# Cross-attention and feed-forward on one core: who empties which PSUM bank, and the order of scores, transposes and P.V

### Which function is being tuned?

```python
# x: (2, 2048, 512), ctx: (2, 128, 512), 16 heads of 32, mask (2, 1, 2048, 128); all float32
q = heads(layernorm(x) @ Wq.T + bq);  k, v = heads(ctx @ Wk.T + bk), heads(ctx @ Wv.T + bv)
scores  = q @ k.T / sqrt(32);  scores = where(mask == 0, -1e9, scores)
out     = softmax(scores) @ v
x       = x + out @ Wo.T + bo
x       = x + relu(layernorm(x) @ W1 + b1) @ W2 + b2
```

### What was edited?

Projections leave the last slot of each head group; in that slot TensorE makes the scores of the group behind it, then transposes, then P.V. VectorE reads a group's scores in its first two slots. The q copies go from VectorE to ScalarE, and the high part of P.V's output from ScalarE to VectorE, so that one engine alone reads each bank's tile; the job semaphore is split in two. The statistics of x are taken a block ahead, those of the second block in the prologue, and the reloads of x are issued ahead of the first store.

```diff
 STEPS = {
-    0: [("q", 1, 0, 1)], 1: [("q", 1, 1, 4)], 2: [("q", 2, 0, 3)], 3: [("q", 2, 3, 4)],
-    4: [("o", 0, 0, 1)], 5: [("o", 0, 1, 4)], 6: [("q", 3, 0, 2)], 7: [("q", 3, 2, 3)],
-    8: [("q", 3, 3, 4)], 9: [("o", 1, 0, 2)], 10: [("o", 1, 2, 4)], 11: [("o", 2, 0, 2)],
-    12: [("o", 2, 2, 4)], 13: [("q0", 0, 0, 3)], 14: [("q0", 0, 3, 4), ("o", 3, 0, 2)], 15: [("o", 3, 2, 4)],
+    0: [("q", 1, 0, 3)], 1: [("q", 1, 3, 4), ("q", 2, 0, 2)], 2: [("q", 2, 2, 4)], 3: [],
+    4: [("o", 0, 0, 3)], 5: [("o", 0, 3, 4), ("q", 3, 0, 1)], 6: [("q", 3, 1, 4)], 7: [],
+    8: [("o", 1, 0, 3)], 9: [("o", 1, 3, 4), ("o", 2, 0, 1)], 10: [("o", 2, 1, 3)], 11: [],
+    12: [("o", 2, 3, 4), ("q0", 0, 0, 2)], 13: [("q0", 0, 2, 4), ("o", 3, 0, 1)], 14: [("o", 3, 1, 4)], 15: [],
 }
-X_SLOTS = {6: 0, 8: 1, 9: 2, 10: 3}
+X_SLOTS = {2: 0, 5: 1, 9: 2, 10: 3}
...
-STATS_SLOTS = {0: 0, 1: 1, 2: 2, 3: 3}
-RSTD_SLOT = 4
-APPLY_SLOTS = {5: 0, 7: 1, 8: 2, 9: 3}
-BIAS_SLOTS = {2: 0, 5: 1, 8: 2, 11: 3}
-
-READS = {0: (0, 1), 1: (2,), 2: (3,), 3: ()}
+STATS_SLOTS = {5: 0, 9: 1, 13: 2, 14: 3}
+RSTD_SLOT = 15
+APPLY_SLOTS = {1: 0, 3: 1, 6: 2, 7: 3}
+BIAS_SLOTS = {1: 0, 5: 1, 9: 2, 12: 3}
+
+READS = {0: (0, 1), 1: (2, 3), 2: (), 3: ()}
...
 for slot in range(UNITS):
-    if slot in PV_SLOTS:
-        RING.append(("pv", PV_SLOTS[slot] - (GROUPS if PV_SLOTS[slot] == GROUPS - 1 else 0)))
     RING.append(("turn", slot - LAG))
     if slot in X_SLOTS:
         RING.append(("x", X_SLOTS[slot]))
+    if slot in PV_SLOTS:
+        RING.append(("pv", PV_SLOTS[slot] - (GROUPS if PV_SLOTS[slot] == GROUPS - 1 else 0)))
...
             def attention(blk):
                 for u in range(UNITS):
                     c, j = divmod(u, 4)
-                    if j == 0:
-                        if blk.first and c == 1:
-                            pe.wait_ge(k_ready, GROUPS)
-                        scores(blk, c)
+                    if j == 3 and not (blk.last and c == GROUPS - 1):
+                        scores(blk, c + 1)
...
-                    if blk.first and u == LAG:
-                        pe.wait_ge(v_ready, B)
-                    if blk.pv(u):
-                        p_v(blk, PV_SLOTS[u], late_by=int(PV_SLOTS[u] == GROUPS - 1))
                     if not (blk.first and u < LAG):
                         turn(blk, u)
                     if u in X_SLOTS:
                         t = X_SLOTS[u]
+                        if blk.first and u == min(X_SLOTS):
+                            pe.wait_ge(v_ready, B)
                         x_turn(ring(blk, "x", t), t, blk.x_no(t) + 1)
+                    if blk.pv(u):
+                        late_by = int(PV_SLOTS[u] == GROUPS - 1)
+                        p_v(blk, PV_SLOTS[u], ring(blk, "pv", PV_SLOTS[u] - late_by * GROUPS), late_by)
...
@@ ScalarE
-                act.activation(oT_hi[:, of.batch, c, :], pv_bank(slot)[:, :], ACT.Copy).then_inc(oT_hi_done, 1)
+            def q_copy(job, src, c, units):
+
+                act.wait_ge(job_done, job + 1)
+                wait(act, scored, units)
+                act.activation(qT[:, c % 2, :], src[:, :], ACT.Identity, bias=bq_col[:, c:c + 1]).then_inc(q_out, 1)
...
                     exps(blk, u)
-                    if blk.pv(u):
-                        oT_out(blk, u)
+                    for kind, which, job, n in blk.jobs(u):
+                        if kind == "q":
+                            q_copy(job, JOB_BANK[n], which, blk.at(UNITS, TILES * (which - 1)))
+                        elif kind == "q0":
+                            q_copy(job, JOB_BANK[n], 0, blk.at(UNITS, TILES * (GROUPS - 1)))
                     if not (blk.first and u < LAG):
                         pT_out(blk, u)
...
@@ VectorE
-            def q_out(job, src, c, units):
-                dve.wait_ge(job_done, job + 1)
-                wait(dve, scored, units)
-                dve.tensor_scalar(qT[:, c % 2, :], src[:, :], bq_col[:, c:c + 1], None, ALU.add).then_inc(job_out, 1)
...
-            def oT_low(blk, slot):
+            def oT_both(blk, slot):
                 of, c = blk.pv(slot)
                 src = RING_BANK[RING.index(("pv", c - (GROUPS if c == GROUPS - 1 else 0))) % 2]
+                dve.wait_ge(pv_done, of.at(GROUPS, c + 1))
+                dve.tensor_copy(oT_hi[:, of.batch, c, :], src[:, :]).then_inc(oT_hi_done, 1)
                 dve.wait_ge(oT_hi_done, of.at(GROUPS, c + 1))
                 dve.tensor_tensor(oT_lo[:, of.batch, c, :], src[:, :],
                                   oT_hi[:, of.batch, c, :].bitcast(F32), ALU.subtract).then_inc(oT_ready, 1)
...
             k_out(2)
-            q_out(0, JOB_BANK[0], 0, 0)
+            for t in range(TILES):
+                count(t, 32)
+                mean(TILES + t, t)
```

More of the change, by code:

```diff
@@ L149, in x_no, with q_no, o_no, bank_free @@
         return self.at(TILES, TILES + t)
[L151 to L155, removed]
+    def q_no(self, c):
+        return self.at(GROUPS, c)
+    def o_no(self, t):
+        return self.at(TILES, t - TILES)
+    def bank_free(self, kind, which):
+        order = [x[:2] for x in self.jobs()]
+        n = order.index((kind, which))
+        done = order[:max(n - 1, 0)]
+        q_count = sum(k != "o" for k, _ in done) - (n == 0 and (self.first or self.prev().first))
+        o_count = sum(k == "o" for k, _ in done) - (n == 0 and not self.first and not self.prev().first)
+        return self.q_no(1) + q_count, self.o_no(0) + o_count
     def pv(self, slot):
@@ L295, in build @@
         inverted = sem("inverted")
-        job_out = sem("job_out")
+        q_out, o_out = sem("q_out"), sem("o_out")
         x_out = sem("x_out")
@@ L379, in store @@
                 def store(t):
-                    sp.wait_ge(job_out, blk.job("o", t) + 1)
+                    sp.wait_ge(o_out, blk.o_no(t) + 1)
                     sp.dma_start(x2_v[1 - b, blk.i - (1 - b), t], res[:, t, :]).then_inc(stored[t], 16)
@@ L400, in attention, with reload @@
                         load_chunk(m)
-                if not blk.first:
-                    store(0)
-                for t in range(TILES):
+                def reload(t):
                     sp.wait_ge(x_done, blk.x_no(t) + 1)
@@ L407, in attention @@
                     sp.dma_start(xn[:, t, :], src).then_inc(in_x[t], 16)
+                reload(0)
+                reload(1)
                 if not blk.first:
+                    store(0)
                     residual(0)
+                reload(2)
+                reload(3)
+                if not blk.first:
                     for t in range(1, TILES):
@@ L425, in _ @@
                     if t >= 0:
-                        sp.wait_ge(job_out, O_LAST + t + 1)
+                        sp.wait_ge(o_out, (NB - 1) * TILES + t + 1)
                         sp.dma_start(x2_v[B - 1, PAIRS - 1, t], res[:, t, :]).then_inc(stored[t], 16)
@@ L463, in three, with job_steps @@
                 return pe.matmul(out_ap, a_hi, b_hi, start=False, stop=stop)
-            def job_steps(job, dst, kind, which, k0, k1, blk=None):
-                if k0 == 0:
-                    wait(pe, job_out, job - 1)
+            def job_steps(dst, kind, which, k0, k1, blk=None):
                 tok = slice(which * P, (which + 1) * P)
@@ L505, in scores @@
                 wait(pe, maxed, blk.at(UNITS, TILES * c))
-                pe.wait_ge(job_out, blk.q_ready(c))
+                pe.wait_ge(q_out, blk.q_no(c) + 1)
+                batch = blk.batch if c < GROUPS else 1 - blk.batch
                 for t in range(TILES):
@@ L510, in scores @@
                         last = pe.matmul(S_BANK[j][:, t * KEYS:(t + 1) * KEYS], qT[own, c % 2, t * P:(t + 1) * P],
-                                         kT[own, c, blk.batch, :], start=True, stop=True)
+                                         kT[own, c % GROUPS, batch, :], start=True, stop=True)
                         if t == TILES - 1:
@@ L522, in turn, with p_v @@
                 last.then_inc(turned, 1)
-            def p_v(blk, c, late_by=0):
-                dst = ring(blk, "pv", c - late_by * GROUPS)
+            def p_v(blk, c, dst, late_by=0):
                 of = blk.prev() if late_by else blk
@@ L565, in _ @@
             pe.wait_ge(wq_split, 2)
-            job_steps(0, JOB_BANK[0], "q0", 0, 0, KC)
+            job_steps(JOB_BANK[0], "q0", 0, 0, KC)
             pe.wait_ge(k_ready, 2)
+            scores(blocks_first[0], 0)
             def attention(blk):
@@ L584, in attention @@
                             pe.wait_ge(x_out, blk.x_no(TILES - 1) + 1)
-                        job_steps(blk.job(kind, which), JOB_BANK[blk.bank(kind, which)], kind, which, k0, k1, blk)
+                        if k0 == 0:
+                            q_count, o_count = blk.bank_free(kind, which)
+                            wait(pe, q_out, q_count)
+                            wait(pe, o_out, o_count)
+                        job_steps(JOB_BANK[blk.bank(kind, which)], kind, which, k0, k1, blk)
```

(41 more changed lines are left out.)

### Where does the old version spend its time?

One profiled execution on the slowest core, in us unless ns is written; L12 is line 12 of the kernel. 1 busy time (PEld: TensorE's weight loads), 2 busy tenths in 40 slices (PEclk: granted clock), 3 DMA queues, 4 the chain that ended last, 5 costly groups with the idle time before them and its releaser, 6 DMA issues.

```text
span 1113.4 us, 18059 instructions
## 1 busy us (share of the span) xinstructions
PE 1070.2 (96%) x5988; PEld 850.5 (76%) x5988; DVE 520.6 (47%) x1833; ACT 392.1 (35%) x1348; POOL 332.8 (30%) x314
## 2 busy tenths in 40 slices
PE   8789999999999799999999999999999999999998
PEld 7456676666666578888888888888888888888887
DVE  6768778678787534342243233224224224323222
ACT  3678787788778611111111111111111111111110
POOL 2466556565586869510002002002002002000100
PEclk9999999999999999999999999999999999999999
DMA  9102132121422263030030012003003003002001
GB/s 331 29 21 86 58 106 67 59 95 58 143 95 87 76 189 114 1 114 1 1 102 12 0 38 75 0 3 110 0 0 113 0 0 113 0 0 75 1 1 38
DMA packets 46191, 67.09 MB, mean 60 GB/s; under 512 B 4272, under 2 KB 17072, under 8 KB 46128
## 3 DMA queue, kind: packets, MB, share of 16 engines
q1 hardware_dynamic: 45696, 66.34, 18.1%
q10 hardware_dynamic: 432, 0.01, 0.0%
HBM read 49.56 MB, written 16.78 MB: 60 GB/s over the span
## 4 chain that ended last, share of the span: by engine, by line
PE 72%; issue 9%; POOL 8%; DVE 6%; ACT 4%; DMA 1%; SPq 0%; POOLq 0%; DVEq 0%
PE bank L461 22%; PE bank L463 22%; PE bank L462 22%; POOL sc L961 5%; ACT sc L696 3%; DVE sc L862 2%; POOL res L948 1%; PE bank L510 1%; PE bank L489 1%; PE bank L531 1%; PE bank L521 1%; DMA wq_raw<-in_wqT 1%; ACT pT L689 1%; DVE xT_hi L768 1%; PE bank L539 1%
## 5 line engine op out<-in xcount | busy, mean ns | idle before, releaser
L737 ACT ACTIVATE h_raw<-bank,b_col 128x512 f32<-128x512 f32 x128 | 88.2, 690 | 592.7 <-PE bank L463 592.7
L892 DVE CAST h_hi<-h_raw 128x512 fp32r<-128x512 f32 x128 | 64.9, 507 | 457.0 <-ACT h_raw L737 457.0
L696 ACT ACTIVATE sc<-sc,neg_max 128x128 f32<-128x128 f32 x512 | 198.7, 391 | 78.0 <-DVE neg_max L862 76.2
L461 PE MATMUL bank<-w_chunk,h_lo 128*128 128x512 f32 x512 | 200.4, 391 | 0.0
L461 PE MATMUL bank<-xT_hi,w_chunk 128*128 128x512 f32 x512 | 199.4, 389 | 0.0
L463 PE MATMUL bank<-w_chunk,h_hi 128*128 128x512 f32 x512 | 199.3, 389 | 0.0
L463 PE MATMUL bank<-xT_hi,w_chunk 128*128 128x512 f32 x512 | 199.3, 389 | 0.0
L462 PE MATMUL bank<-w_chunk,h_hi 128*128 128x512 f32 x512 | 199.3, 389 | 0.0
L462 PE MATMUL bank<-xT_lo,w_chunk 128*128 128x512 f32 x512 | 199.2, 389 | 0.0
L961 POOL TENSOR_TENSOR sc<-sc,row_inv 128x512 f32<-128x512 f32 x128 | 137.8, 1079 | 148.9 <-DVE row_inv L851 148.9
L948 POOL TENSOR_TENSOR res<-res,b_row 128x512 f32<-128x512 f32 x32 | 45.3, 1448 | 411.1 <-DMA res<-x_between 411.1
(11 more groups left out here) (61 smaller groups left out, 1258.0 us busy)
## 6 DMA issues: line engine op xcount, KB each, us to landing
xn<-in_x SPq DMA_DIRECT2D x32, 256.0 KB, 2.7
res<-in_x SPq DMA_DIRECT2D x32, 256.0 KB, 2.7
x_between<-res SPq DMA_DIRECT2D x32, 256.0 KB, 2.1
w_stage<-in_w SPq DMA_DIRECT2D x32, 256.0 KB, 3.3
xn<-x_between SPq DMA_DIRECT2D x32, 256.0 KB, 2.6
res<-x_between SPq DMA_DIRECT2D x32, 256.0 KB, 3.4
out<-res SPq DMA_DIRECT2D x32, 256.0 KB, 2.2
mask_sb<-in_mask SPq DMA_DIRECT2D x8, 256.0 KB, 3.2
```

Source lines behind the costliest of these rows:

```text
L461: pe.matmul(out_ap, a_lo, b_hi, start=start, stop=False)
L696: last = act.activation(sc[:, n, t, :], sc[:, n, t, :], ACT.Exp, bias=neg_max[:, n, t:t + 1], scale=-1.0, accum_out=row_sum[:, n, t:t + 1])
L737: act.activation(h_raw[:, m % 2, :], UP_BANK[m % 2][:, :], ACT.Relu, bias=b1_col[:, m:m + 1]).then_inc(relued, 1)
L892: dve.tensor_copy(h_hi[:, m % 2, :], h_raw[:, m % 2, :]).then_inc(hi_done, 1)
```

### What were the times without the change?

| what | us |
|---|---|
| time, median of 3 runs (1117.56 to 1121.72) | 1121.26 |
| the profiled execution's own time | 1115.18 |
| its span | 1113.4 |
| PE busy in the span | 1070.2 |
| DVE busy | 520.6 |
| ACT busy | 392.1 |
| POOL busy | 332.8 |

### Faster or slower?

Change in run time: -1.2%.

The changed kernel takes 1106.7 us, the median of four runs (1106.12 to 1109.71), against 1121.38 us of the kernel before in the same comparison: a ratio of 0.9882, with a 95% interval from 0.9854 to 0.991, or 14.7 us by the medians. The forecast was 1112, between 1097 and 1123.

What follows compares the result with a forecast made beforehand. TensorE's own work nearly bounds attention, with 2 to 3 us idle a block hung on the P.V loop. Blocks give 5 to 6 us, edges some 3 less statistics: about 9, so 1112 us, 8 times in 10 between 1097 and 1123.

Steps and rivals of the forecast that it cites:

- the same sign: Whole kernel: faster by over 0.5% given 0.61, within 0.5% 0.25, slower 0.14.
- What bounds the kernel: Attention half: TensorE close to bound by its own work, busy 42.17 of 45 us in a middle block.
- a loop from one P.V to the next: Attention: P.V, scores, row maxima, three exponentials with transposes copied out, P.V; 10.45 us in the trace, forecast 9.9.
- a cost in the prologue: Prologue: the statistics of x take something off the some 3 us gained at the edges; no size given.
- its first part: From P.V to the first exponential: some 3.6 us instead of 4.1, with scores made before P.V.
- The length of a block: Attention block: about 11.9, 10.5, 10.5 and 10.5 us, 43.5 in sum; 0.8 us less, times seven, 5 to 6 us.
- the price of the q copies: Copies moved to ScalarE lengthen the loop about 0.65 us each: two in first group, one each in second and fourth.
- a wait behind one: First group: transposes of its last slot wait for the q copy just made, before P.V, another 0.65 us.
- The edges: Outside the seven block gains: some 3 us more gained, less what the statistics cost in the prologue.

### Why was the prediction right in its time and wrong in its source?

The forecast was 1112 us, a gain of about 9; 1106.7 was measured, 14.7 below the 1121.38 of before, with the same sign and within the range.

**What bounds the kernel: right.** It was said that TensorE is nearly bound by its own work in attention, with 2 to 3 us of idle a block to win. Over six middle blocks its idle fell from 17.9 to 9.5 us of 270, and a block went from 44.49 to 43.20 us. The feed-forward half stayed at 721.7 us.

**Where the idle hangs: the step that failed.** "The idle time hangs on a loop from one P.V to the next" covered only half of it: TensorE's waits for ScalarE's copies in that loop were 8.8 us of the 17.9, and 8.1 of them are still there after the change. Another 7.4 us were the transposes of x waiting for VectorE, and these fell in the longest stretch, the one with three of the four x transposes, 12.52 us between two P.V, where VectorE itself was busy for 11.34. The forecast gave the new schedule of x no gain at all and counted it only as a cost in the prologue. Yet that is the main cause of the measured outcome: with the schedule of x alone in the old kernel, the time fell by 10.3 us, to 1109.77, and TensorE's idle to 9.9 us of the 270; with it alone put back in the new kernel the time rose by 9.2 us, to 1115.91. With the work on x spread over the block and its statistics taken a block ahead, VectorE has emptied the bank and normalised the tile before TensorE comes to it. Which of these parts of the schedule does most was not tried.

**The loop itself: its first part right in length, but not by what was said to shorten it.** P.V to the first exponential was forecast at 3.6 us instead of 4.13, and is 3.42. But it was put down to the scores no longer standing between. With the scores put back behind P.V it is 3.52: VectorE empties P.V's bank first, for 1.4 us, and the scores run beside that. In the traced stretch before, the scores were done 0.42 us ahead of their first read, and a q copy of 0.74 us stood there in VectorE's program instead; in the new kernel it stands there no more. In two other groups of a block VectorE did wait for the scores, 7.9 us of the 270, but with both evictions on VectorE that wait is gone even where the scores come behind P.V. The scores now stand ready at 122.64 us (121.47 + 1.17) and are first read at 126.53; at 125.20 VectorE had waited 1.68 us for P.V's output, which comes first in its program. The Trainium skill, page "PSUM — Partial Sum Buffer", section "Engine vs sequencer instructions", says "ScalarE/VectorE/GpSimdE queues are strict FIFO", and this trace agrees: made early, the scores still were not read early. The move is worth 5.2 us all the same, because scores in the last slot fill a wait of TensorE (1.51 us without them, 0.84 with them).

**The length of a block: 43.5 us forecast, 43.20 measured, and in good part luck.** The sum took 9.9 us a stretch for the loop, 39.6 a block, and let q copies on ScalarE add the rest. With both copies put back to the engines of before, a block takes 41.71 us, and TensorE is busy for 41.53 of it: so the floor is TensorE's own work, some 2 us a block above that loop. Against that the price of the q copies was put too high. In the first group the place was right: 1.95 us were forecast for two copies and a wait behind one, TensorE waits 0.84 us there, and the stretch falls from 11.46 to 10.22 us, by 1.24, with the copies put back. In the two groups with one copy each 0.65 was forecast, and putting the copies back takes off 0.05 and 0.10. The group with no q copy was put at 10.5 without a term for it and took 10.70. These errors cancelled.

**What the moved copies cost:** with both put back the time is 1098.69 us, 8 us better than the change as made. Moving only the q copies behind the copies of transposed probabilities gave 3.2 us by the medians. So of the parts of the change that were tried one costs: giving each bank's tile to one engine.

**The edges: nothing in sum.** Some 3 us were forecast there, less the cost of the statistics in the prologue, and more idle was to be won in the first block. In the traces the last P.V of the first block starts 1.9 us later than before (81.07 us instead of 79.13), at a granted clock of 0.93 instead of 0.96 between 28 and 75 us; the last block, from P.V to P.V, is 3.2 us shorter (41.09 instead of 44.26), where the ones between gain about 1.3. How much of the 1.9 us is the clock and how much the statistics was not tried. That the time came out 14.7 us lower and not 9.1 as in the traces goes with the granted clock of the runs, of which the forecast had no term.

**What was never priced:** the empty last slot. With the old table of projections in the otherwise changed kernel the time is 1139.57 us, slower than before the change; with the work in that slot, six matmuls stand ahead of a P.V for 1.5 us, and behind it come VectorE's score reads and ScalarE's exponentials.

### What carries over to other kernels?

Sum the idle of the bounding engine over the stage by what ended each wait, before choosing one loop to explain it: here two kinds of wait of 7 us each lay side by side in different groups, and a rearrangement of an input's preparation, priced at nothing, removed one of them. Work that is made earlier helps only as far as its reader, an engine with a program in fixed order, comes to it earlier; else it helps only as filler. A copy moved to another engine is priced by what stands right behind it in that engine's program, not by that engine's busy share: ScalarE had 8.1 us of waits in a block, and yet a copy of 0.67 us ahead of the one that TensorE needed let TensorE wait 0.84; moved behind, it made that stretch 0.58 us shorter.

### What did the runs show that was not expected?

In the first block, and up to the start of the second, the granted clock differs between kernels whose TensorE shows about the same busy time. By stretches, 56 to 84 us, the kernel before with the x schedule alone:

```profile
56.00:84.00 28.00, 23.94 (x164) 16.63 (x168) 16.51 (x96) 20.50 (x87) 19.06 (x19) 0.76 0.10 30
```

And the whole change:

```profile
56.00:84.00 28.00, 24.11 (x209) 17.32 (x208) 17.35 (x94) 21.27 (x89) 19.16 (x19) 0.95 0.11 33
```

At 0.76 against 0.95 TensorE starts 164 matmuls instead of 209 in the same busy time, so equal busy time is not equal work. In the first of the two, the clock stands twice at 0.50, the lower of its two levels (1.2 GHz instead of 2.4), each time after TensorE had stood mostly idle. One of them:

```profile
68.00:72.00 4.00, 0.78 (x4) 0.23 (x8) 2.27 (x11) 4.00 (x19) 3.92 (x4) 0.70 0.22 66
72.00:76.00 4.00, 4.00 (x44) 2.51 (x36) 0.69 (x1) 1.80 (x6) 2.98 (x4) 0.50 0.00 0
```

The last P.V of the first block starts at 83.83 us there and at 81.07 in the whole change, which is 2.8 of the 4.2 us by which the spans differ (1108.5 and 1104.3), though the middle blocks take 43.07 and 43.20 us. The clock in this stretch may account for that, but it was not tried by itself.
